# Differential self attention: the first token half of each pair of heads combined by GpSimd, the second by VectorE

### What is the reference?

```python
s1 = einsum('bhqd,bhkd->bhqk', q, k1) * SCALE      # causal mask on both
s2 = einsum('bhqd,bhkd->bhqk', q, k2) * SCALE
attn = softmax(s1) - lam * softmax(s2)
denom = maximum(sum(abs(attn), axis=-1), 1e-6)
attn = attn / denom
out = einsum('bhqk,bhkd->bhqd', attn, v)
```

### What was edited?

For each pair of heads GpSimd multiplies the second branch of both heads of the first token half by their ratios, in place, and then adds the first branch, writing `at0`. These are two operations over 128x256 elements. They stand in GpSimd's order behind the first six subtractions of line 473. VectorE keeps the two combinations of the second token half and all sums of absolute values; the sum over `at0` waits for GpSimd. TensorE and ScalarE wait for both halves by separate semaphores.

```diff
@@ GpSimd @@
             for p in range(PAIRS):
                 if p == WR:
+                    for i in range(AH // 2):
+
+                        one = ex0[:, i % 2, :, 1, :]
+                        pool.wait_ge(ratio_ready, 2 * (i + 1))
+                        nc.gpsimd.tensor_tensor(one, one, ratio[:, 0, 2 * i:2 * i + 2].unsqueeze(2).to_broadcast([P, 2, P]), op=ALU.mult).then_inc(a0_scaled, 1)
+                        if i >= 2:
+                            pool.wait_ge(aT_psum, 2 * (i - 1))
+                            pool.wait_ge(a_summed, i - 1)
+                        pool.wait_ge(a0_scaled, i + 1)
+                        nc.gpsimd.tensor_tensor(at0[:, i % 2], one, ex0[:, i % 2, :, 0, :], op=ALU.add).then_inc(a0_ready, 1)
                     inverse_deviation(2)
@@ ScalarE @@
                     if k >= 2:
-                        act.wait_ge(a_ready, 4 * (k - 1))
+                        act.wait_ge(a_ready, 2 * (k - 1))
+                        act.wait_ge(a0_ready, k - 1)
@@ VectorE @@
                 for h in (2 * i, 2 * i + 1):
-                    mark(nc.vector.scalar_tensor_tensor(ratio[:, :, h], rec2[:, :, h], neglam[:, h:h + 1], esum[:, :, 0, h], ALU.mult, ALU.mult))
+                    nc.vector.scalar_tensor_tensor(ratio[:, :, h], rec2[:, :, h], neglam[:, h:h + 1], esum[:, :, 0, h], ALU.mult, ALU.mult).then_inc(ratio_ready, 1)
                 if i >= 2:
                     dve.wait_ge(aT_psum, 2 * (i - 1))
-                dve.wait_ge(vstep, steps[0])
+                dve.wait_ge(ratio_ready, 2 * (i + 1))
                 for h in (2 * i, 2 * i + 1):
-                    for t, ex, a in ((0, ex0, at0), (1, ex1, at1)):
-                        nc.vector.scalar_tensor_tensor(a[:, i % 2, h % 2, :], ex[:, i % 2, h % 2, 1, :], ratio[:, t, h:h + 1], ex[:, i % 2, h % 2, 0, :], ALU.mult, ALU.add).then_inc(a_ready, 1)
-                dve.wait_ge(a_ready, 4 * (i + 1))
-                for t, a in ((0, at0), (1, at1)):
-                    mark(nc.vector.tensor_reduce(absum[:, t, heads], a[:, i % 2], AX.X, ALU.add, apply_absolute_value=True))
+                    nc.vector.scalar_tensor_tensor(at1[:, i % 2, h % 2, :], ex1[:, i % 2, h % 2, 1, :], ratio[:, 1, h:h + 1], ex1[:, i % 2, h % 2, 0, :], ALU.mult, ALU.add).then_inc(a_ready, 1)
+                dve.wait_ge(a_ready, 2 * (i + 1))
+                mark(nc.vector.tensor_reduce(absum[:, 1, heads], at1[:, i % 2], AX.X, ALU.add, apply_absolute_value=True))
+                dve.wait_ge(a0_ready, i + 1)
+                nc.vector.tensor_reduce(absum[:, 0, heads], at0[:, i % 2], AX.X, ALU.add, apply_absolute_value=True).then_inc(a_summed, 1)
@@ TensorE @@
                 p, e = i // 2 % 2, i % 2
-                pe.wait_ge(a_ready, 2 * (i + 1))
+                pe.wait_ge(a_ready, i + 1)
+                pe.wait_ge(a0_ready, i // 2 + 1)
```

More of the change, by code:

```diff
@@ L307, in build @@
         as_psum, amax_ready, aexp_ready, a_ready, aT_psum, aT_ready, ao_psum = (sem(n) for n in ("as_psum", "amax_ready", "aexp_ready", "a_ready", "aT_psum", "aT_ready", "ao_psum"))
-        as_shared = sem("as_shared")
+        as_shared, ratio_ready, a0_scaled, a0_ready, a_summed = sem("as_shared"), sem("ratio_ready"), sem("a0_scaled"), sem("a0_ready"), sem("a_summed")
         rden_ready, rdenT_psum, onT_ready = sem("rden_ready"), sem("rdenT_psum"), sem("onT_ready")
@@ L909, in _ @@
             dve.wait_ge(vstep, steps[0])
+            dve.wait_ge(a_summed, AH // 2)
             step(nc.vector.scalar_tensor_tensor(den[:], esum[:, :, 0, :], DENOM_MIN, absum[:], ALU.mult, ALU.max))
```

### Where does the old version spend its time?

How to read it: one execution, slowest core, us unless ns; L and a number is a source line. 1 busy time by engine, 2 the same in 40 slices (tenths; PEclk the granted TensorE clock), 3 DMA queues, 4 the chain that set the end, 5 groups by cost and what they waited for, 6 DMA issues and landing times.

```text
span 547.1 us, 7073 instructions
## 1 busy us (share of the span) xinstructions
PE 513.9 (94%) x2587; PEld 328.0 (60%) x2587; DVE 343.5 (63%) x511; ACT 289.8 (53%) x497; POOL 326.1 (60%) x217
## 2 busy tenths in 40 slices
PE   4999999999999999999999999999997787899997
PEld 3778775455445455445455455556476544799996
DVE  3388884666755777754777741533345997337885
ACT  2867735434367645357855355445537885134542
POOL 2433526877777998878998878676769200112441
PEclk9999999999999999999999999999999575999999
DMA  6222002000000000000000452000191000000000
GB/s 211 78 77 78 1 1 93 1 0 2 0 0 1 2 0 0 2 0 1 1 2 0 155 202 104 1 0 2 39 366 58 1 1 1 1 1 1 2 2 19
DMA packets 11642, 20.59 MB, mean 38 GB/s; under 512 B 1110, under 2 KB 7896, under 8 KB 11224
## 3 DMA queue, kind: packets, MB, share of 16 engines
q1 hardware_dynamic: 11608, 20.15, 10.7%
HBM read 19.88 MB, written 0.26 MB: 37 GB/s over the span
## 4 chain that ended last, share of the span: by engine, by line
PE 78%; DVE 10%; ACT 5%; DMA 4%; issue 1%; SPq 1%; POOL 0%; DVEq 0%; ACTq 0%
PE ACC L1121 19%; PE S L1110 11%; PE S L1111 11%; PE MX L1014 6%; PE ACC L1340 5%; PE S L1296 5%; PE MX L1029 4%; PE S L1052 4%; DVE mpart L759 4%; PE S L1064 3%; DMA sw_sb<-sw_dram 2%; PE S L983 2%; ACT ex L646 2%; DMA wq_sb<-wq_dram 1%; PE MX L1252 1%
## 5 line engine op out<-in xcount | busy, mean ns | idle before, releaser
L417 POOL TENSOR_TENSOR sum_p<-sum_p,probs 128x512 f32<-128x512 f32 (+1 forms) x124 | 220.4, 1777 | 55.5 <-ACT probs L570 39.9
L570 ACT ACTIVATE probs<-S 128x1024 f32<-128x1024 f32 x128 | 126.2, 1026 | 130.9 <-PE S L1111 127.3
L759 DVE TENSOR_REDUCE mpart<-MX 128x2 f32<-128x1024 f32 x112 | 137.0, 1223 | 74.6 <-PE MX L1014 45.2
L1121 PE MATMUL ACC<-probs,V 128*64 128x512 f32 x512 | 123.5, 604 | 0.0
L1110 PE MATMUL S<-Q,K 128*128 128x512 f32 x256 | 103.9, 406 | 3.0 <-ACT Q L479 2.5
L1111 PE MATMUL S<-Q,K 65*128 65x512 f32 x256 | 101.4, 396 | 0.0
L804 DVE TENSOR_TENSOR ACC<-ACC,probs 128x512 f32<-128x512 f32 x65 | 45.2, 696 | 37.1 <-ACT probs L570 37.0
L1110 PEld LDWEIGHTS S<-Q,K 128*128 128x128 f32 x256 | 48.4, 189 | 27.1 <-issue 5.7
L1121 PEld LDWEIGHTS ACC<-probs,V 128*64 128x64 f32 x512 | 31.2, 136 | 54.0 <-issue 41.8
L1111 PEld LDWEIGHTS S<-Q,K 65*128 65x128 f32 x256 | 48.6, 190 | 9.1
L473 POOL TENSOR_TENSOR w2hl<-w_sb,w2hl 128x256 fp32r<-128x256 f32 x32 | 23.5, 740 | 37.3 <-ACT w2hl L479 37.3
(11 more groups left out here) (217 smaller groups left out, 899.4 us busy)
## 6 DMA issues: line engine op xcount, KB each, us to landing
w_sb<-w_dram SPq DMA_DIRECT2D x2, 4096.0 KB, 13.8
raw<-ctxT_dram SPq DMA_DIRECT2D x8, 512.0 KB, 3.6
sw_sb<-sw_dram SPq DMA_DIRECT2D x2, 1024.0 KB, 14.3
wq_sb<-wq_dram SPq DMA_DIRECT2D x1, 1024.0 KB, 7.0
wo_sb<-wo_dram SPq DMA_DIRECT2D x1, 1024.0 KB, 4.9
awk_sb<-awk_dram SPq DMA_DIRECT2D x2, 512.0 KB, 5.4
awq_sb<-awq_dram SPq DMA_DIRECT2D x1, 512.0 KB, 4.0
xs<-x_dram SPq DMA_DIRECT2D x1, 256.0 KB, 2.7
```

Of the source, the lines that this page charges most:

```text
L417: nc.gpsimd.tensor_tensor(total[:, cols], total[:, cols], probs[:, T % RING, cols], op=ALU.add).then_inc(psum_added, 1)
L570: nc.scalar.activation(probs[:, T % RING], S[T % 2].rearrange("p u q -> p (u q)"), ACT.Exp, scale=XSCALE).then_inc(probs_ready, 1)
L759: nc.vector.tensor_reduce(mpart[:, c, 2 * u:2 * u + 2], src[:], AX.X, ALU.max).then_inc(mx_reduced, 1)
L1121: last = mm(ACC[HD * b:HD * b + HD, 0, :], V[:, t, g * HD:g * HD + HD], probs[:, T % RING, b * 512:b * 512 + 512], start=(t == 0), stop=(t ...
```

### How fast was the old version?

| What | Value |
| --- | --- |
| Time, median of 3 runs (lowest to highest) | 547.6 us (546.82 to 547.85) |
| The profiled execution, its own time | 548.93 us |
| Its span | 547.1 us |
| Mean granted TensorE clock | 0.968 |
| Busy PE / DVE / ACT / POOL | 513.9 / 343.5 / 289.8 / 326.1 us |
| Stage of the self attention in the span | about 419 to 470 us |

### What was predicted before the run?

The prediction took VectorE to bound the self attention where the change acts. Masks' delays of 1.6 us plus the first pair's 0.8 us made +2.4 us, to 550.0 us, range 547.4 to 552.8 us.

### Did it help?

About level: a run takes 0.41% more time than it did.

| | Before | After |
| --- | --- | --- |
| Time, median of 10 runs (lowest to highest) | 547.53 us (545.46 to 548.15) | 550.2 us (548.71 to 551.7) |
| Ratio to before, 95% interval | | 1.0041 (1.0022 to 1.0060) |
| The profiled execution, its own time / its span | 548.93 / 547.1 us | 548.71 / 546.9 us |
| VectorE / GpSimd busy | 343.5 / 326.1 us | 345.8 / 336.8 us |

The kernel became slower by 0.41%, some 2.2 us (the interval is 1.2 to 3.3 us; the two medians lie 2.7 us apart). The two profiled executions happen to be equally long: that of before lies above the median of its runs, that of after is the shortest of its ten, and the stretch ahead of the first pair's ratios, where both kernels do the same work, was 1.27 us shorter in it.

The account below looks back on a forecast made before the run.

Parts of the forecast that it names:

- VectorE's own order bounds the stage: In the self attention, VectorE's order without a gap leads from 428 to 444 us, about 4.8 us per pair.
- The removed combinations: The two shorter combinations of each pair leave VectorE: an estimated 0.5 to 0.6 us of the four combinations' 1.41 us.
- GpSimd holds up the rest: Beside GpSimd in every pair, the two remaining combinations take some 1.4 us, leaving VectorE's turn near its old length.
- Transposes come 0.8 us later: Transposes wait for GpSimd, 0.8 us longer; masks then delay the maxima 0.4 us in some four half-clock pairs: 1.6 us.
- The first pair loses 0.8 us: In the first pair GpSimd is free only at 427.26 us, so transposes start later and the maxima lose 0.8 us.
- The way to the other side: GpSimd doesn't hold up VectorE, each of eight pairs 0.5 us shorter: 543.8 us; faster by over 0.2% had chance 0.12.

### Why the time came out near the forecast, and which step failed

The change made the kernel slower by 0.41% (1.0022 to 1.0060), from 547.53 to 550.2 us. The forecast was 550.0 us. Its direction and size held, but its sum was made up of the wrong terms: two errors of opposite sign nearly cancelled, and that the time was met so closely is luck.

**The main cause: VectorE is held up while GpSimd works beside it, by more than the change takes off it.** Alone, the four combinations of a pair take 1.41 us and the two that are left take 0.88 us, so the change removes 0.53 us. Beside GpSimd's two operations the two take 1.76 us, which gives back 0.88 us. Net, a pair is 0.35 us longer, and the steps from pair to pair in the trace agree: 5.18 us instead of 4.82. Three runs show it, the first of them without a longer way over GpSimd for anyone. With the same GpSimd work added to the kernel before, on a tile that nobody reads, the four combinations took 2.40 us and the kernel 553.28 us. With GpSimd's operations cut to 8 of 128 columns, the two took 0.88 us and the kernel 545.84 us. With GpSimd started only after VectorE's combinations, they took 0.88 us as well, and the kernel 554.94 us, because then VectorE waited for GpSimd and for the masks.

Point by point:

- *VectorE's own order bounds the stage.* It held for the pairs in the middle. It missed that late in the stage VectorE had also waited 1.52 us for TensorE in one pair, at half clock. In the profile after, that pair has no such wait, and its step is 1.25 us shorter. Some 0.4 us of the wait are covered by VectorE's longer turn; 1.1 us, by an estimate from the rows of both traces, are gone because TensorE had the full clock there after the change (granted 1.00 from 453 to 459.6 us, 0.50 before). It also missed the end of the stage, where the chain goes over GpSimd, TensorE and ScalarE and not over VectorE.
- *The removed combinations are worth 0.5 to 0.6 us.* It held: 0.53 us.
- *GpSimd holds up the rest, "so I expect some 1.4 us for these and VectorE's turn near its old length".* This step failed, and it is the one that matters. The mechanism was right and its size too small: 1.76 us, not 1.4, and a turn 0.35 us longer than the old one. The estimate scaled from four combinations that took 2.30 us beside GpSimd. These ran from 425.89 to 428.19, and GpSimd's subtractions ended at 427.26. So that row mixes disturbed and undisturbed instructions and is too low as a measure of the disturbance. Where GpSimd starts together with VectorE, the loss is 0.88 us for two combinations and 0.99 us for four: it follows what GpSimd does, not a share of what VectorE does.
- *Transposes come 0.8 us later, so the masks cost 0.4 us in some four pairs at half clock, 1.6 us.* This step failed too. The delay is there, 1.58 us after the first combination instead of 0.81 us. The cost is not: outside the first pair VectorE waits for the masks once, for 0.15 us. The spare time at half clock was 0.4 us as forecast, and VectorE's turn grew by 0.35 us, which together hide the 0.8 us: the maxima can start 0.46 us after the first mask does (428.53 and 428.99 in the first pair), and in a middle pair at half clock the first mask now starts at 438.85 and the maxima at 439.33. With GpSimd started after VectorE the same wait did appear, 0.31 to 0.82 us in a pair, after 0.81 to 0.91 us of waiting for GpSimd.
- *The first pair loses 0.8 us, because GpSimd is still at its subtractions.* It held, and was a little larger: the step from this pair to the second grew from 6.60 to 7.71 us. With the first pair left on VectorE it went back to 6.67 us, and the kernel took 549.42 us.
- *The way to the other side: GpSimd doesn't hold up VectorE, eight pairs are 0.5 us shorter, 543.8 us.* GpSimd does hold it up. Even with its operations cut short the kernel took 545.84 us, as two pairs then waited 0.95 and 1.23 us for TensorE. (Eight times 0.5 us from 547.6 us would be 543.6 us.)

So the masks' 1.6 us, which were forecast and didn't come, stand against a longer VectorE, which was not forecast and did. In the trace the seven steps between pairs add up to +1.85 us: +1.11 for the first, +1.99 for the five others that grew, -1.25 for the one that had waited for TensorE. To the end of the stage it is +1.05 us: the last of these steps is not in the chain there, and TensorE had a higher clock there as well. The measured 0.41% is 2.2 us. The two traces don't add up to it term by term: the granted clock of single executions moves the late part of the stage by as much as the change does. That the slowdown is not itself one of the clock is borne out by executions with the same mean granted clock of 0.968: five of the kernel before, among those repeated beside the experiments, took 548.25 to 548.88 us, two of the changed one 551.15 and 551.7 us.

The Trainium skill, "SBUF — State Buffer", section "Who interferes with whom", gives a rule for this: a VectorE instruction with two inputs in SBUF contends with a GpSimd instruction that reads SBUF, and one with at most one such input does not, outside the modes that use two ports. Both halves agree with the runs here: `scalar_tensor_tensor` over two SBUF tiles went from 0.88 to 1.76 us for two, while the reduction, with one input, took 0.69 us beside GpSimd as without it. The same page of the Trainium skill, in "SBUF: two separate sides", calls the port pair that the two share an exclusive lock and not a bandwidth split. That fits a loss that is set by GpSimd's operations; the records here don't show who holds the port at which moment.

### What carries over to other kernels?

Before work is moved from VectorE to GpSimd, look at what VectorE will run at that moment: if it has two SBUF inputs, count most of GpSimd's own time as added to VectorE, and compare that with what is removed (here 0.88 us against 0.53 us). Beside GpSimd belong VectorE's one-input operations, if the consumers can wait that long; here they couldn't, and that order took 554.94 us. When the price of a disturbance is read from a row, check that the disturber was running for the whole of it, and check whether the neighbouring wait that you add survives once the first effect has made everything longer. When a wait vanishes between two traces, compare the granted clock of the stretch before you credit the change with it.

### What did the runs show of the hardware?

- From the third pair on, GpSimd's two operations have spans of 0.61 and 0.72 to 0.74 us, whether VectorE combines beside them or not. It is VectorE alone that pays in these pairs, 0.88 us of GpSimd's 1.33 us.
- With 16 elements in a partition instead of 256, GpSimd's operations still have spans of 0.22 us each, but the combinations beside them took 0.88 us, no more than alone. So about 0.2 us of each span seems not to hold VectorE up. An estimate from that, 0.61 + 0.72 - 2 x 0.22 = 0.89 us, comes out at the loss of 0.88 us.
- An earlier start didn't spare VectorE. With GpSimd's work added to the kernel before, a pair's first combination started at 444.03 us and GpSimd's product at 444.07 us; the combination, 128x128 elements, took 0.80 us. In the run with the first pair left on VectorE one of the same form took 0.34 us with GpSimd idle.
- The same code behind the seventh pair's ratios took 11.51 us in one trace and 13.84 us in another; from 464 to 468 us TensorE's mean granted clock was 1.00 and 0.50.
- Very short instructions are hit as well: the two `ratio` instructions on 128x2 elements took 1.36 us together beside GpSimd's subtractions, and 0.36 us in the later pairs.
